# Sum over states by accumulating transposes, and a two-operation log rest, in a state-space stage

## The diff under test

The sum over states: in place of one float32 matmul with the identity as weights, each step makes two 128x128 transposes of `hc` that accumulate in PSUM, so that the sum stands turned (tokens on partitions). After the 16 states ScalarE copies it to SBUF (`yT`), TensorE turns it back with two more transposes into the other half of the bank, and the gates read it there; the first gate operation writes its result to PSUM too. The gates stand at steps 9 and 10 of the next block, before at 5 and 6; the output matmuls and their additions move six and five steps later.

The log rest: ScalarE makes w = 1 + u, one VectorE operation makes (w - 1) - u, and one subtracts that from delta. `x_dbl` has one buffer instead of two, and two VectorE scratch tiles are gone.

```diff
--- before.py
+++ after.py
@@ -733,13 +733,12 @@
             xc = sb("xc", [P, 2, JD, QT])
             yz = sb("yz", [P, NY, JD, QT])
             delta = sb("delta", [P, 2, JD, QT])
-            xdbl = sb("x_dbl", [R + 2 * N, 2, QT])
+            xdbl = sb("x_dbl", [R + 2 * N, QT])
             xpad = sb("x_padded", [P, 2, QB, S + 3])
             acc = sb("conv_sum", [P, 2, QT])
             prod = sb("tap_product", [P, 2, QT])
             th = sb("tanh", [P, 2, QT])
-            gsum = sb("y_sum", [P, QT])
-            spc = sb("log_rest", [P, QT])
+            yT = sb("y_turned", [P, TQ, P])
             NA = 3
             dA = sb("dA", [P, NA, QT])
             hs = sb("state", [P, 4, QT])
@@ -777,6 +776,8 @@
             da_ok, sc = sem("dA_ready"), sem("state_ready")
             hc_ok = sem("state_C_ready")
             y_mm = sem("y_summed")
+            yt_cp, y_bk = sem("yT_copied"), sem("y_turned_back")
+            w_ok = sem("one_plus_exp_ready")
             yo = sem("y_gated")
             o_mm, o_ad = sem("out_done"), sem("out_added")
             chain = sem("m_dve_chain")
@@ -810,8 +811,9 @@
             TANH_Z, GATE_Z, TANH_X, GATE_X = 13, 14, 17, 19
             XDBL, XCP, D0, DUNIT, LOG, SUM = 76, 84, 86, 3, 117, 123
 
-            OUT = {6 + 36 * t + 4 * j: (t, j) for t in range(TQ) for j in range(JD)}
-            ADD_OUT = {39: 0, 76: 1}
+            OUT = {12 + 36 * t + 4 * j: (t, j) for t in range(TQ) for j in range(JD)}
+            ADD_OUT = {44: 0, 81: 1}
+            Y_EVAC, Y_BACK, GATE_Y = 5, 6, 9
 
             def units(T, first, every):
 
@@ -830,7 +832,7 @@
                                         :, ds(z * DI + (2 * jj + b) * P, P)].rearrange("(k p) n -> p k n", p=P)
                                         ).then_inc(win_in[b], 16)
                         sp.wait_ge(bc_cp, 2 * q + 2)
-                        sp.dma_start(bc_d[q], xdbl[R:R + 2 * N, q % 2, :]).then_inc(bc_out, 16)
+                        sp.dma_start(bc_d[q], xdbl[R:R + 2 * N, :]).then_inc(bc_out, 16)
                         sp.wait_ge(bc_out, 16 * q + 16)
                         if q >= 2:
                             sp.wait_ge(yo, 2 + JD * (q - 1))
@@ -923,7 +925,7 @@
                                 if q > 1:
                                     pe.wait_ge(o_ad, TQ * (q - 1))
                             pe.wait_ge(d_rd, JD * q + u + 1)
-                            pe.matmul(cols(bank_d), Wdt[:, u, :], xdbl[0:R, q % 2, :],
+                            pe.matmul(cols(bank_d), Wdt[:, u, :], xdbl[0:R, :],
                                       start=True, stop=True).then_inc(d_mm, 1)
 
                     def last_out(j, banks=(bank_x, bank_z[0])):
@@ -950,13 +952,24 @@
                         if js[-1] == JD - 1:
                             mm.then_inc(o_mm, 1)
 
+                    def turn_y(J):
+                        pe.wait_ge(yt_cp, J + 1)
+                        for i in range(TQ):
+                            mm = pe.transpose(bankY[J % 2][:, QT + i * P:QT + (i + 1) * P], yT[:, i, :], ident[:, :])
+                        mm.then_inc(y_bk, 1)
+
                     def step(q, j, n):
                         J = JD * q + j
                         if n == 0:
                             pe.wait_ge(yo, J + 1)
                         pe.wait_ge(hc_ok, 4 + J * N + n + 1)
-                        pe.matmul(bankY[j % 2][:, 0:QT], ident[:, :], hc[:, n % 4, :],
-                                  start=(n == 0), stop=(n == N - 1)).then_inc(y_mm, 1)
+                        for i in range(TQ):
+                            mm = pe.matmul(bankY[j % 2][:, i * P:(i + 1) * P], hc[:, n % 4, i * P:(i + 1) * P],
+                                           ident[:, :], is_transpose=True, start=(n == i == 0),
+                                           stop=(n == N - 1 and i == TQ - 1))
+                        mm.then_inc(y_mm, 1)
+                        if n == Y_BACK and J > 0:
+                            turn_y(J - 1)
                         if q > 0 and N * j + n in OUT:
                             t, jo = OUT[N * j + n]
                             out_part(q - 1, t, (jo,))
@@ -964,6 +977,7 @@
                             last_out(j - 1)
 
                     quarters(slot, step)
+                    turn_y(JD * NQ - 1)
                     last_out(JD - 1)
 
                 @block.scalar
@@ -1020,17 +1034,32 @@
                         act.wait_ge(abs_ok, JD * q + u + 1)
                         act.activation(uq(q)[:, u, :], uq(q)[:, u, :], ACT.Exp, scale=-1.0).then_inc(u_ok, 1)
 
+                    def one_plus(q, u, k):
+
+                        act.wait_ge(u_ok, JD * q + u + 1)
+                        act.wait_ge(part_ok, JD * q + u)
+                        act.activation(prod[:, u % 2, :], uq(q)[:, u, :], ACT.Identity, bias=1.0).then_inc(w_ok, 1)
+
+                    def copy_y(J):
+                        act.wait_ge(y_mm, 4 + N * (J + 1))
+                        act.wait_ge(y_bk, J)
+                        act.activation(yT[:, :, :], bankY[J % 2][:, 0:QT].rearrange("p (i d) -> p i d", d=P),
+                                       ACT.Copy).then_inc(yt_cp, 1)
+
                     def slot(q, T):
                         for what, every, places in (
                                 (pad_x, UNIT, (PAD,)), (conv, UNIT, TAP), (tanh_z, UNIT, (TANH_Z,)), (tanh_x, UNIT, (TANH_X,)),
-                                (rectify, DUNIT, (D0 + 3,)), (exp_abs, DUNIT, (D0 + 4,))):
+                                (rectify, DUNIT, (D0 + 3,)), (exp_abs, DUNIT, (D0 + 4,)),
+                                (one_plus, DUNIT, (D0 + 5,))):
                             for k, first in enumerate(places):
                                 for u in units(T, first, every):
                                     what(q, u, k)
                         if T == XCP:
                             act.wait_ge(bc_mm, q + 1)
+                            if q > 0:
+                                act.wait_ge(bc_out, 16 * q)
                             for r in (slice(0, R), slice(R, R + 2 * N)):
-                                act.activation(xdbl[r, q % 2, :], bank_x[r, 0:QT], ACT.Copy).then_inc(bc_cp, 1)
+                                act.activation(xdbl[r, :], bank_x[r, 0:QT], ACT.Copy).then_inc(bc_cp, 1)
                         if T == LOG:
                             act.wait_ge(part_ok, 1 + JD * (q + 1))
                             act.activation(uq(q), uq(q), ACT.Ln, bias=1.0).then_inc(ln_ok, 1)
@@ -1040,12 +1069,15 @@
                         if j in (0, JD // 2) and n == 0:
                             act.wait_ge(dl_ok, 2 * q + 1 + (j > 0))
                             act.wait_ge(neg_ok, 2)
+                        if n == Y_EVAC and i > N:
+                            copy_y(JD * q + j - 1)
                         act.wait_ge(sc, i + 1)
 
                         act.activation(batches(dA[:, i % NA, :])[:, :, 1:S], batches(delta[:, q % 2, j, :])[:, :, 1:S],
                                        ACT.Exp, scale=chan[:, j, n:n + 1]).then_inc(da_ok, 1)
 
                     quarters(slot, step)
+                    copy_y(JD * NQ - 1)
 
                 @block.vector
                 def _(dve):
@@ -1076,18 +1108,15 @@
                     def log_rest(q, u, part):
                         U, uu, dl = JD * q + u, uq(q)[:, u, :], delta[:, q % 2, u, :]
                         if part == 0:
-                            dve.wait_ge(u_ok, U + 1)
-                            dve.wait_ge(part_ok, U + 1)
-                            last["rest"] = c.count(dve.tensor_scalar(spc[:, :], uu, 1.0, -1.0, ALU.add, ALU.add))
-                        elif part == 1:
-                            dve.wait_ge(chain, last["rest"])
-                            last["rest"] = c.count(dve.tensor_tensor(spc[:, :], uu, spc[:, :], ALU.subtract))
+                            dve.wait_ge(w_ok, U + 1)
+                            last["rest"] = c.count(dve.scalar_tensor_tensor(prod[:, u % 2, :], prod[:, u % 2, :], 1.0, uu,
+                                                                            ALU.subtract, ALU.subtract))
                         else:
                             dve.wait_ge(chain, last["rest"])
-                            dve.tensor_tensor(dl, dl, spc[:, :], ALU.add).then_inc(part_ok, 1)
+                            dve.tensor_tensor(dl, dl, prod[:, u % 2, :], ALU.subtract).then_inc(part_ok, 1)
 
                     def slot(q, T):
-                        for what, first, every, parts in ((gate_z, GATE_Z, UNIT, 1), (gate_x, GATE_X, UNIT, 1), (log_rest, D0 + 6, DUNIT, 3)):
+                        for what, first, every, parts in ((gate_z, GATE_Z, UNIT, 1), (gate_x, GATE_X, UNIT, 1), (log_rest, D0 + 7, DUNIT, 2)):
                             for part in range(parts):
                                 for u in units(T, first + part, every):
                                     what(q, u, part)
```

(10 more changed lines are left out.)

## The program it belongs to

```python
# x: 16 x 64 x 512, so 1024 tokens; D_INNER 1024, D_STATE 16, DT_RANK 64
x_e, z = split(x @ W_in); xc = silu(conv4(x_e) + conv_b)
delta_r, Bmat, Cmat = split(xc @ W_x)
delta = softplus(delta_r @ W_dt + b_dt)
deltaA = exp(delta[..., None] * A)
H = scan over tokens: H = deltaA * H + delta * Bmat * xc
y = einsum('bldn,bln->bld', H, Cmat) + xc * D
out = (y * silu(z)) @ W_out
```

## Where the time went without the edit

| | |
|---|---|
| measured time, median of 3 | 1923.28 us (1921.34 to 1924.83) |
| profiled execution, its own time | 1925.69 us |
| its span | 1923.8 us |
| granted TensorE clock, mean | 0.927 |
| PE busy | 1676.8 us (87%) |
| DVE busy | 1394.5 us (72%) |
| ACT busy | 1079.7 us (56%) |
| POOL busy | 525.6 us (27%) |

### Profiler output for the unedited kernel

How to read it: one execution, slowest core, us unless ns; L and a number is a source line. 1 busy time by engine, 2 the same in 40 slices (tenths; PEclk the granted TensorE clock), 3 DMA queues, 4 the chain that set the end, 5 groups by cost and what they waited for, 6 DMA issues and landing times. The chain is left out here.

```text
span 1923.8 us, 26956 instructions
## 1 busy us (share of the span) xinstructions
PE 1676.8 (87%) x7634; PEld 1267.9 (66%) x7634; DVE 1394.5 (72%) x2431; ACT 1079.7 (56%) x1945; POOL 525.6 (27%) x696
## 2 busy tenths in 40 slices
PE   6799999999999986598799798888745999999991
PEld 4488888888888864365376365444344888888881
DVE  4254655546555452499999999999944999999983
ACT  3644444444444434566566666654414888888871
POOL 0200000000000003288688688677612000000003
PEclk9999999999999987799799799889956999999996
DMA  5000011000110004411210210200082355362104
GB/s 202 22 30 31 30 48 41 30 30 30 47 52 21 1 1 125 132 55 53 69 53 19 106 45 23 89 1 1 0 290 77 120 197 200 122 244 77 33 17 142
DMA packets 84032, 139.72 MB, mean 73 GB/s; under 512 B 8112, under 2 KB 41024, under 8 KB 83952
## 3 DMA queue, kind: packets, MB, share of 16 engines
q1 hardware_dynamic: 78496, 121.27, 18.6%
q0 software_dynamic: 5456, 17.54, 2.8%
HBM read 227.27 MB, written 18.48 MB: 128 GB/s over the span
## 5 line engine op out<-in xcount | busy, mean ns | idle before, releaser
L877 POOL TENSOR_TENSOR state_C<-state,BC_rows 128x256 f32<-128x256 f32 x512 | 391.5, 765 | 166.4 <-DVE state L1159 156.2
L958 PE MATMUL bankY<-state_C,ident 128*128 128x256 f32 x1024 | 360.1, 450 | 86.8 <-POOL state_C L877 84.5
L1159 DVE TENSOR_TENSOR_SCAN state<-dA,bank_dx 128x256 f32<-128x256 f32 x512 | 345.6, 675 | 13.5 <-DVE bank_dx L1117 8.6
L958 PEld LDWEIGHTS bankY<-state_C,ident 128*128 128x128 f32 x1024 | 184.5, 208 | 242.0 <-POOL state_C L877 200.8
L1045 ACT ACTIVATE dA<-delta,channel_params 128x252 f32<-128x252 f32 x512 | 248.2, 501 | 131.4 <-DVE state L1159 129.1
L642 DVE TENSOR_REDUCE neg_max<-bankS 128x1 f32<-128x512 f32 x128 | 88.3, 691 | 216.9 <-PE bankS L507 211.6
L1117 DVE TENSOR_TENSOR bank_dx<-bank_dx,BC_rows 128x256 f32<-128x256 f32 x512 | 211.1, 413 | 1.1
L246 PE MATMUL bankJ<-Wv_HL,ctxT_HL 128*128 128x512 f32 x768 | 193.2, 402 | 1.5 <-DVE ctxT_HL L259 1.5
L246 PE MATMUL bankJ<-ctxT_HL,Wk_HL 128*128 128x512 f32 x768 | 192.0, 399 | 0.0
L850 POOL DMA_DIRECT2D channel_params<-in_L_attn_A_log x1 | 0.9, 911 | 642.3 <-POOLq L126 642.3
L246 PEld LDWEIGHTS bankJ<-Wv_HL,ctxT_HL 128*128 128x128 f32 x768 | 143.6, 192 | 30.8 <-issue 1.9
(11 more groups left out here) (207 smaller groups left out, 2803.4 us busy)
## 6 DMA issues: line engine op xcount, KB each, us to landing
Ve<-in_L_ffn_V SPq DMA_DIRECT2D x25, 2048.0 KB
We<-in_L_ffn_W SPq DMA_DIRECT2D x25, 2048.0 KB
Woe<-in_L_ffn_W_out SPq DMA_DIRECT2D x25, 2048.0 KB
ctx_rows<-in_ctx SPq DMA_DIRECT2D x16, 1024.0 KB, 6.0
Win<-in_L_attn_W_in SPq DMA_DIRECT2D x64, 256.0 KB, 3.1
BC_rows<-bc_scratch SPq DMA_DIRECT2D x16, 1024.0 KB, 10.8
slot_rows_scratch<-zeros SPq DMA_DIRECT2D x16, 368.0 KB
slot_rows<-slot_rows_scratch SPq DMA_DIRECT2D x23, 256.0 KB, 2.8
```

The costliest lines, as they stand in the source:

```text
L877: pl.tensor_tensor(hc[:, n % 4, :], hs[:, n % 4, :], BC[:, q % 2, 1, n, :], ALU.mult).then_inc(hc_ok, 1)
L958: pe.matmul(bankY[j % 2][:, 0:QT], ident[:, :], hc[:, n % 4, :], start=(n == 0), stop=(n == N - 1)).then_inc(y_mm, 1)
L1159: dve.tensor_tensor_scan(hs[:, n % 4, :], dA[:, i % NA, :], bx[i % NX], 0.0, ALU.mult, ALU.add).then_inc(sc, 1)
```

## A guess before measuring

VectorE was taken to set the pace, busy 49.09 us in a typical 50 us of the state-space stage. The sum 1923.3 - 6.5 - 5.5 + 1.5 was given as about 1911 us, range 1900 to 1921.

## On the chip

The kernel now needs 0.51% more time.

The changed kernel takes 1932.34 us (median of 5 runs, 1929.77 to 1934.85), the kernel before 1922.26 us on the same chip. The ratio is 1.0051, 95% interval [1.0036, 1.0066]: slower by about 10 us. The profiled execution took 1929.77 us, with a span of 1927.9 us against 1923.8 before, so it shows 4.1 us, the smaller part of that difference.

A forecast was written before the change was run, and what follows sets the result against it.

The forecast's parts named there:

- ScalarE's new operations cost nothing: State-space stage: 64 added ScalarE operations of about 0.45 us, 29 us in all, set no limit, as ScalarE has idle time.
- TensorE gets less to do, and that costs nothing: Sum over states: two transposes take 0.33 us per step against 0.70, so TensorE has less work even with 64 turns back.
- The gates move to steps with no other extra VectorE work: Gates in the state-space stage: they move four steps later, to steps without other extra VectorE work; no time was counted.
- The last gate operation, 591 to about 410 ns: Last gate operation on VectorE: reading its sum from PSUM saves 0.18 us 32 times, some 5.5 us.
- The log rest, 6 to 7 us: Log rest on VectorE: the 273 ns operation moves to ScalarE, 8.7 us over 32 units, counted as 6 to 7.
- A longer end, 1.5 us: End of the kernel: a copy, a turn back and two more hand-offs add about 1.5 us once.
- The way named for a slower kernel: Sum over states: accumulating transposes cost 0.1 us more than the matmul pair over 300 steps, about 1953 us; slower 0.07.

## Review

### Why the prediction was wrong

The forecast was 1911 us, faster with a chance of 0.82; the time was 1932.34 us, ratio 1.0051 [1.0036, 1.0066]. The cause is the turned sum. With the sum by identity matmul put back and all else left as changed, the kernel took 1915.97 us, 16.4 us less; the profiled executions show 8.9 us of it in the stretch over states. Two mechanisms of it are shown, each with one edit to the changed kernel: ScalarE's copy of the sum one step earlier gave 1924.96 us, and a useless matmul with zero weights in 15 of 16 steps (the zero matmul), which lifts the stage's granted clock from 0.78 to 0.93, gave 1925.43 us. Both together gave 1922.92 us, so they overlap, and some 7 us stay with the turned sum undivided.

The forecast added up what VectorE saves (6.5 us for the log rest, 5.5 us for the last gate operation), took back 1.5 us for a longer end, and put the two new ScalarE operations, TensorE's new work and the moved gates at nothing. Its terms, 1923.3 - 6.5 - 5.5 + 1.5, make 1912.8 us and not 1911.

- **ScalarE's new operations cost nothing, as it is idle more than a third of the stage.** This step failed. The copy of the turned sum is 373 ns, and ScalarE has the time on average. But it takes its instructions in order, and at step 5 of a block with preparation it stands waiting, 1.99 us, for GpSimd's addition of a tap of the convolution. The copy was put behind that wait and in front of the exponential that the scan needs, so the scan of step 5 came 1.68 us after that of step 4 instead of 1.40. With the copy one step earlier it is 1.40 again.

- **TensorE gets less to do, and that costs nothing.** This step failed too. The first half is true: the sum took 258.3 us of TensorE instead of 360.1, though 0.25 us for a transpose and not the 0.165 us of the forecast. But with transposes in place of the matmul pairs the granted clock over the stage fell from 0.91 to 0.78, with a stretch at 0.50 that had been at 0.68, and the gates' wait went from 2.2 us (for the sum) to 9.9 us (for the turn back). With the zero matmul in and the clock at 0.93 that wait was 4.3 us, and TensorE, with more instructions, was part of a faster kernel. Whether the clock fell because transposes replaced matmuls, or because TensorE had less to do, no run separates. The Trainium skill, "TensorE: Matmul & The Clock Gate", Part 4 (PE-mode transpose), says that the full clock does not engage for transpose mode. The trace agrees in part: at 1225 to 1250 us, where most of TensorE's work was transposes, the granted clock was 0.50; at 1000 to 1050 us, with many projections between the transposes, it was 0.97, and a transpose took 300 ns in the mean, against 446 ns in the other stretch.

- **The gates move to steps with no other extra VectorE work, counted as zero.** This was too favourable. At the old place the first gate operation cost nothing in blocks with preparation: VectorE was waiting for the exponential anyway (1.40 us with the gate there, and 1.40 with it gone and the copy early). At the new place it costs its full 0.39 us. The second had cost 0.79 us at the old place (2.04 to 1.25) and costs 0.33 now. Over all blocks, with the sum by matmul in both, the two steps that had held the gates became 20.6 us shorter (98.4 to 77.8) and the two that hold them now 21.8 us longer (61.4 to 83.2): the move took back what the shorter gate operation saved.

- **The last gate operation, 591 to about 410 ns, some 5.5 us.** The duration was right: 401 ns. Before, it had a median of 408 ns and a maximum of 948; one of 0.86 us ran beside a GpSimd product and ended after it. The Trainium skill, "SBUF — State Buffer", Who interferes with whom, says that a VectorE instruction with two SBUF inputs contends with a GpSimd one that reads SBUF; that agrees with the trace. Between the first and the last scan, 15 of these operations began while GpSimd was at work before the change, and took 416 to 948 ns; after it, with one input in PSUM, 3 did, and took 417 or 418 ns. As fewer ran beside GpSimd at the new place, the traces do not tell how much of the 190 ns is due to PSUM. What it was worth is not shown by itself. From the kernel with the log rest alone, 1921.42 us, to that with all of the change but the turned sum, 1915.97 us, the time fell by 5.5 us, but the later output matmuls and additions and the single `x_dbl` buffer lie between them too, and the traces show 2.6 us from first to last scan.

- **The log rest, 6 to 7 us.** The term was about four times too large. The shorter log rest alone gave 1921.42 us against 1922.98 us, ratio 0.9990 [0.9981, 1.0000]. The removed operation is 273 ns long but shortened its step by 0.20 us (1.11 to 0.91), since neighbours on VectorE overlap, and not in every step.

- **A longer end, 1.5 us.** What follows the last scan grew by 0.3 us (535.0 to 535.3).

- **The way named for a slower kernel,** transposes dearer than the matmul pair, at about 1953 us: not what happened. They keep TensorE busy for less. The loss that is explained came from the copy and from the clock, which the forecast had not priced.

### What to carry to other kernels

A new instruction on an engine with idle time is priced by what it stands behind and in front of: look in the timeline for the wait at that step, and put the instruction ahead of the wait, not between it and what the pacing engine needs. Work that is moved out of a step where its engine was waiting anyway was free there and is not free elsewhere. Before making TensorE's work shorter, or replacing matmuls by transposes, in a stage that another engine paces, look at the granted clock of that stage, since all of TensorE's other work there pays if it falls.

### What was not expected of the hardware

- With one 128x256 matmul pair per step replaced by two 128x128 transposes, the granted clock over 581 us fell from 0.91 to 0.78, and 480 added matmuls of zero weights brought it to 0.93 and made the kernel 6.9 us faster.
- A VectorE tensor-scalar operation of 273 ns shortened its step by only 0.20 us, and gate operations of 0.48 and 0.40 us lengthen theirs by 0.39 and 0.33 us.
- The same VectorE operation on 128x256 float32 took up to 948 ns with both inputs in SBUF beside GpSimd, and 424 ns at most with one in PSUM, where few of them ran beside GpSimd.
